# Reordering the mixture's first expert, the statistics, the source counts and the pair groups in a fused GNN and mixture kernel

**Profile.** How to read it: one execution, slowest core, us unless ns; L and a number is a source line. 1 busy time by engine, 2 the same in 40 slices (tenths; PEclk the granted TensorE clock), 3 DMA queues, 4 the chain that set the end, 5 groups by cost and what they waited for, 6 DMA issues and landing times. The chain is left out here.

```text
span 3377.7 us, 36033 instructions
## 1 busy us (share of the span) xinstructions
PE 2947.4 (87%) x8129; PEld 1273.4 (38%) x8129; DVE 2101.9 (62%) x3312; ACT 1848.4 (55%) x4924; POOL 1389.0 (41%) x1531
## 2 busy tenths in 40 slices
PE   3988887899998799998799999699999999969888
PEld 1322333333334333334333333344444544434334
DVE  7888864888884699885588887544555131251121
ACT  4666644899994799994799996322222211100010
POOL 5777740777770577772377774001111000020000
PEclk9999998999999999999899999898999889989955
DMA  6777751777771677772477775101000101000000
GB/s 202 210 211 210 211 144 35 242 207 207 210 210 34 206 210 210 210 207 77 160 210 205 210 210 172 44 0 28 16 16 16 64 13 37 25 28 0 5 27 4
DMA packets 153436, 417.44 MB, mean 124 GB/s; under 512 B 38038, under 2 KB 46689, under 8 KB 152934
## 3 DMA queue, kind: packets, MB, share of 16 engines
q0 software_dynamic: 109632, 358.78, 36.6%
q1 hardware_dynamic: 42265, 53.83, 5.1%
q10 hardware_dynamic: 1338, 2.62, 0.2%
HBM read 393.76 MB, written 16.75 MB: 122 GB/s over the span
## 5 line engine op out<-in xcount | busy, mean ns | idle before, releaser
L696 POOL DMA_INDIRECT gathered_rows<-node_table,src_i x1368 | 1295.4, 947 | 737.9 <-DMA node_table<-xe 308.1
L962 PE MATMUL sum_ps<-gathered_rows,one_hot_dst 128*128 128x512 f32 x2736 | 1335.8, 607 | 100.7 <-DVE gathered_rows L725 42.5
L725 DVE SCALAR_TENSOR_TENSOR gathered_rows<-we_ps,weight_neg,gathered_rows 128x512 f32<-128x512 f32 x1368 | 975.5, 746 | 171.2 <-DMA gathered_rows<-node_table,src_i 114.3
L962 PEld LDWEIGHTS sum_ps<-gathered_rows,one_hot_dst 128*128 128x128 f32 x2736 | 482.1, 190 | 614.6 <-issue 544.4
L885 ACT ACTIVATE dst_distance<-iota_dst,dst_neg 128x128 f32<-128x128 f32 x1368 | 528.0, 386 | 0.0
L870 ACT ACTIVATE hT<-iota_src_odd,pair_src_neg 128x1251 bf16<-128x1251 int16 x360 | 478.5, 1329 | 89.0 <-PE mm_ps L1070 88.4
L737 DVE TENSOR_TENSOR agg<-sum_ps,agg 125x512 f32 x684 | 468.2, 684 | 75.8 <-PEq L965 70.9
L893 ACT ACTIVATE one_hot_dst<-dst_distance 128x128 f32<-128x128 f32 x1368 | 406.2, 297 | 147.5 <-PE sum_ps L962 142.3
L1070 PE MATMUL mm_ps<-hT 128*128 128x417 bf16 x1080 | 250.6, 340 | 78.0 <-PE sum_ps L962 20.0
L1070 PEld LDWEIGHTS mm_ps<-hT 128*128 128x128 bf16 x1080 | 81.0, 96 | 397.4 <-issue 160.7
L1766 DVE SCALAR_TENSOR_TENSOR x_nodes<-out_ps,gate,x_nodes 125x512 f32<-125x512 f32 x80 | 60.1, 751 | 212.0 <-PE out_ps L1676 212.0
(11 more groups left out here) (308 smaller groups left out, 2547.6 us busy)
## 6 DMA issues: line engine op xcount, KB each, us to landing
gathered_rows<-node_table,src_i POOLq DMA_INDIRECT x1368, 3.7
node_table<-xe SPq DMA_DIRECT2D x40, 256.0 KB, 2.0
gine_w<-in_L_gnn_W SPq DMA_DIRECT2D x8, 1024.0 KB, 15.8
moe_w<-in_L_ffn_W SPq DMA_DIRECT2D x16, 512.0 KB, 4.4
pair_sums<-sums_of_pairs SPq DMA_DIRECT2D x1, 3127.5 KB, 10.8
pair_sums_in<-pair_sums SPq DMA_DIRECT2D x1, 3127.5 KB, 12.1
q_and_peak<-qT SPq DMA_DIRECT2D x8, 312.5 KB, 3.3
k_and_one<-kT SPq DMA_DIRECT2D x8, 312.5 KB, 4.4
```

The costliest lines, as they stand in the source:

```text
L696: gp.indirect_dma_start(out=rowsb[:, s, :], out_offset=None, in_=k.node_table[:, :], in_offset=bass.IndirectOffsetOnAxis(ap=k.src_i[:, t:t ...
L725: vec.scalar_tensor_tensor(rowsb[:, s, :], we_ps[:], k.weight_neg[:, t:t + 1], rowsb[:, s, :], ALU.mult, ALU.max).then_inc(mixed, 1)
L962: pe.matmul(sum_ps[g % BANKS][:], hot[:, s, :], rowsb[:, s, :], start=(j == 0), stop=(j == TG - 1)).then_inc(slot_free, 1)
```

**Starting point.**

| what | value |
|---|---|
| median of the timed runs | 3380.38 us |
| the profiled execution's own time | 3379.42 us |
| its span | 3377.7 us |
| PE busy | 2947.4 us, 87% |
| DVE busy | 2101.9 us, 62% |
| ACT busy | 1848.4 us, 55% |
| POOL busy | 1389.0 us, 41% |
| mean granted TensorE clock | 0.943 |

**Task.**

```python
x0 = x
for l in range(4):                                  # GINE layers
    m = relu(x[src] + edge_weight @ We[l] + be[l])
    agg = segment_sum(m, dst)
    h = batchnorm(((1 + eps[l]) * x + agg) @ W1[l] + b1[l])
    x = relu(relu(h) @ W2[l] + b2[l])
x = x0 + x
...                                                 # attention, 8 heads, gives y (1250 x 512)
gate = softmax(y @ gate_W + gate_b)                 # 8 experts
hid = gelu(einsum('bnd,edf->bnef', y, W1) + b1)     # 256 hidden per expert
eo = einsum('bnef,efd->bned', hid, W2) + b2
x = x + einsum('bned,bne->bnd', eo, gate)           # the mixture
z = layernorm(x)
sums = segment_sum((z @ wn)[dst], src)              # neighbour mean
counts = segment_sum(ones, src)
x = x + z @ wc + sums / counts[:, None] + bias
...                                                 # a small unit on the normed rows
```

**Modification.** Five things are done. The starts of the pair groups are spread over 165 groups of each gather loop and not 171. The mixture's hardware loops over experts become plain code without the copy of the bias b1, and PE does the first expert's hidden layer before it turns the gate and multiplies by b2; ACT does the exponential and the copies of the turned gate behind the first expert's Gelus, and DVE unpacks `pairs` before it adds the b2 products. POOL sums `pairs` over the blocks during the mixture. DVE takes the statistics of each block of x behind its add in the last expert. In the neighbour mean, PE turns a chunk of blocks as soon as its blocks are normalised, and POOL adds the bias, block by block.

```diff
-    PAIR_AT = [i * NG // GPL for i in range(GPL)]
+    PAIR_AT = [i * (NG - 6) // GPL for i in range(GPL)]
...
-        centred, b1_set = S("centred"), S("b1_set")
+        centred, stats_set, edges_steps = S("centred"), S("stats5_set"), S("edges_of_steps")
...
-                with sp.Fori(0, EXPERTS // 2) as q:
-                    for h in range(2):
-
-                        sp.wait_ge(expert_free, 2 * q + h + 1)
-                        sp.dma_start(w1[:, h], a["L0_ffn_W1"].rearrange("e (c p) n -> p (e c) n", p=P)
-                                     [:, ds((2 * q + h) * KC, KC), :]).then_inc(expert_loaded[h], 16)
-                        sp.dma_start(w2[:, h], a["L0_ffn_W2"].rearrange("e (c p) n -> p (e c) n", p=P)
-                                     [:, ds((2 * q + h) * FC, FC), :]).then_inc(expert_loaded[h], 16)
+                for e in range(EXPERTS):
+                    if e >= 2:
+                        sp.wait_ge(expert_free, e - 1)
+                    sp.dma_start(w1[:, e % 2], weights(a["L0_ffn_W1"][e])).then_inc(expert_loaded[e % 2], 16)
+                    sp.dma_start(w2[:, e % 2], weights(a["L0_ffn_W2"][e])).then_inc(expert_loaded[e % 2], 16)
...
-                pe.wait_ge(gate_set, 1)
-                for b in range(NB):
-                    if b >= 4:
-                        pe.wait_ge(gateT_set, b // 4)
-                    last = pe.transpose(tr_ps[(b // 4) % 2][0:EXPERTS, (b % 4) * NP:(b % 4 + 1) * NP],
-                                        gate[:, b, :], k.ident[0:NP, 0:NP])
-                    if b % 4 == 3 or b == NB - 1:
-                        last.then_inc(gate_turned, 1)
-                pe.wait_ge(gateT_set, NCH)
-                for b in range(NB):
-                    if b >= 3:
-                        pe.wait_ge(added, b - 2)
-                    pe.matmul(out_ps[b % 3][0:NP, :], gateT[:, b * NP:(b + 1) * NP], b2[:], start=True, stop=True
-                              ).then_inc(out_ready, 1)
-                with pe.Fori(0, EXPERTS // 2) as q:
-                    for h in range(2):
-                        e = 2 * q + h
-                        pe.wait_ge(expert_loaded[h], 32 * (q + 1))
-                        for n, (kind, at) in enumerate(ITEMS):
-                            if kind == "out" and at == 0:
-                                pe.wait_ge(hid_set, (e + 1) * HID)
-                            (hidden if kind == "hidden" else outward)(e, h, at)
-                        pe.wait_ge(out_ready, NB + (e + 1) * NB)
-                        pe.sem_inc(expert_free, 1)
+                def gate_and_b2():
+
+                    pe.wait_ge(gate_set, 1)
+                    for b in range(NB):
+                        if b >= 4:
+                            pe.wait_ge(gateT_set, b // 4)
+                        last = pe.transpose(tr_ps[(b // 4) % 2][0:EXPERTS, (b % 4) * NP:(b % 4 + 1) * NP],
+                                            gate[:, b, :], k.ident[0:NP, 0:NP])
+                        if b % 4 == 3 or b == NB - 1:
+                            last.then_inc(gate_turned, 1)
+                    pe.wait_ge(gateT_set, NCH)
+                    for b in range(NB):
+                        if b >= 3:
+                            pe.wait_ge(added, b - 2)
+                        pe.matmul(out_ps[b % 3][0:NP, :], gateT[:, b * NP:(b + 1) * NP], b2[:], start=True, stop=True
+                                  ).then_inc(out_ready, 1)
+
+                for e in range(EXPERTS):
+                    pe.wait_ge(expert_loaded[e % 2], 32 * (e // 2 + 1))
+                    for j in range(HID):
+                        hidden(e, e % 2, j)
+                    if e == 0:
+                        gate_and_b2()
+                    pe.wait_ge(hid_set, (e + 1) * HID)
+                    for b in range(NB):
+                        outward(e, e % 2, b)
+                    pe.wait_ge(out_ready, NB + (e + 1) * NB)
+                    pe.sem_inc(expert_free, 1)
...
-                act.wait_ge(centred, 1)
-                act.activation(gate[:], gate[:], ACT.Exp).then_inc(gate_exp, 1)
-                for n, (b0, nb) in enumerate(COLS):
-                    act.wait_ge(gate_turned, n + 1)
-                    act.activation(gateT[:, b0 * NP:(b0 + nb) * NP], tr_ps[n % 2][0:EXPERTS, 0:nb * NP], ACT.Copy
-                                   ).then_inc(gateT_set, 1)
-                with act.Fori(0, EXPERTS // 2) as q:
-                    for h in range(2):
-                        e = 2 * q + h
-                        act.activation(b1_now[:, h, :], b1[:, ds(e, 1), :].rearrange("p e c -> p (e c)"), ACT.Copy
-                                       ).then_inc(b1_set, 1)
-                        act.wait_ge(b1_set, e + 1)
-                        for j in range(HID):
-                            ci, m = divmod(j, FC)
-                            b0, nb = COLS[ci]
-                            act.wait_ge(hid_ready, e * HID + j + 1)
-                            act.activation(hidT[:, h, m, b0 * NP:(b0 + nb) * NP], mm_ps[j % 2][:, 0:nb * NP],
-                                           ACT.Gelu_apprx_tanh, bias=b1_now[:, h, m:m + 1]).then_inc(hid_set, 1)
+                for e in range(EXPERTS):
+                    for j in range(HID):
+                        ci, m = divmod(j, FC)
+                        b0, nb = COLS[ci]
+                        act.wait_ge(hid_ready, e * HID + j + 1)
+                        if e == 0 and j == 0:
+                            act.wait_ge(gate_loaded, 64)
+                        act.activation(hidT[:, e % 2, m, b0 * NP:(b0 + nb) * NP], mm_ps[j % 2][:, 0:nb * NP],
+                                       ACT.Gelu_apprx_tanh, bias=b1[:, e, m:m + 1]).then_inc(hid_set, 1)
+                    if e == 0:
+                        act.wait_ge(centred, 1)
+                        act.activation(gate[:], gate[:], ACT.Exp).then_inc(gate_exp, 1)
+                        for n, (b0, nb) in enumerate(COLS):
+                            act.wait_ge(gate_turned, n + 1)
+                            act.activation(gateT[:, b0 * NP:(b0 + nb) * NP], tr_ps[n % 2][0:EXPERTS, 0:nb * NP],
+                                           ACT.Copy).then_inc(gateT_set, 1)
...
                 vec.sem_inc(gate_set, 1)
-                for b in range(NB):
-                    vec.wait_ge(out_ready, b + 1)
-                    vec.tensor_tensor(k.x[:, b, :], k.x[:, b, :], out_ps[b % 3][0:NP, :], ALU.add).then_inc(added, 1)
-
                 vec.wait_ge(pairs_loaded, 16)
                 for b in range(NB):
                     vec.tensor_copy(k.pairs[:, b, 0:1], pair_sums[0:NP, b, 0:1]).then_inc(pairs_set, 1)
                     vec.tensor_tensor(k.pairs[:, b, 1:NW], pair_sums[0:NP, b, 1:NW], pair_sums[0:NP, b, 0:NW - 1],
                                       ALU.subtract).then_inc(pairs_set, 1)
-                with vec.Fori(0, EXPERTS // 2) as q:
-                    for h in range(2):
-                        e = 2 * q + h
-                        for n, (kind, b) in enumerate(ITEMS):
-                            if kind == "out":
-                                vec.wait_ge(out_ready, NB + e * NB + b + 1)
-
-                                vec.wait_ge(added, e * NB + b + 1)
-                                vec.scalar_tensor_tensor(k.x[:, b, :], out_ps[b % 3][0:NP, :], gate[:, b, ds(e, 1)],
-                                                         k.x[:, b, :], ALU.mult, ALU.add).then_inc(added, 1)
+                for b in range(NB):
+                    vec.wait_ge(out_ready, b + 1)
+                    vec.tensor_tensor(k.x[:, b, :], k.x[:, b, :], out_ps[b % 3][0:NP, :], ALU.add).then_inc(added, 1)
+                for e in range(EXPERTS):
+                    for b in range(NB):
+                        vec.wait_ge(out_ready, NB + e * NB + b + 1)
+
+                        vec.wait_ge(added, e * NB + b + 1)
+                        vec.scalar_tensor_tensor(k.x[:, b, :], out_ps[b % 3][0:NP, :], gate[:, b, e:e + 1],
+                                                 k.x[:, b, :], ALU.mult, ALU.add).then_inc(added, 1)
+                        if e == EXPERTS - 1:
+                            vec.wait_ge(added, NB * (e + 1) + b + 1)
+                            vec.bn_stats(k.stats5[:, b, :], k.x[:, b, :]).then_inc(stats_set, 1)
+                vec.wait_ge(stats_set, NB)
                 vec.wait_ge(added, NB * (EXPERTS + 1))
                 vec.wait_ge(pairs_set, 2 * NB)
+
+            @block.gpsimd
+            def _(gp):
+                ch = Chain(gp, edges_steps)
+                for d in range(1, NB):
+                    gp.wait_ge(pairs_set, 2 * d + 2)
+                    ch.step(gp.tensor_tensor(k.edges_of[:], k.pairs[:, 0, :] if d == 1 else k.edges_of[:],
+                                             k.pairs[:, d, :], ALU.add))
...
                 @block.gpsimd
                 def _(gp):
-
-                    ch = Chain(gp, pool_steps)
```

(56 more changed lines are left out.)

**Outcome.** New time over old: 1.0039, so close to no change.

The changed kernel takes 3395.72 us (median of seven runs, 3387.14 to 3398.75) against 3380.93 us of the kernel before (seven runs). The ratio is 1.0039 with a 95% interval of 1.0027 to 1.005: slower by about 13 us, where 3363 us was forecast. (The ratios in this document go by all executions and not by the two medians, which lie 14.8 us apart.) The profiled execution took 3398.75 us, the longest of the seven; its span is 3397.0 us, its mean granted clock 0.940.

The account below looks back on a forecast made before the run. Each changed stage has its own limit: PE is busy almost throughout the mixture, POOL's gathers pace the gather loops. Norm -21, gate +11, gather loops -6, hardware loops -1 sum to -17, so 3363 us, range 3353 to 3373.

Parts of the forecast that it names:

- the norm: Norm behind the last expert: statistics (6.0 us) and slowed normalisations (13.7 us) leave the path, 21 us off.
- the gate: Gate with b2 in the mixture: exposed softmax, b2 at half clock and a stall cost 11 us with the clock.
- the gather loops: Gather loops: last pair add and its matmuls moved out of the tail, about 2 us in each of three layers, 6 off.
- the hardware loops: Dropping the hardware loops gives 1 us.
- 6 us of stall: In b2: DVE unpacks pairs (14.3 us) before adding b2's blocks, three PSUM banks hold three blocks; about 6 us.
- way to no gain: POOL's sums slow DVE's adds, ACT falls behind in denser loops by 5 us a layer: 3388 us; within 0.2%, chance 0.09.
- The first expert ahead of b2: Mixture: exponential behind ACT's last Gelu leaves softmax and turns (about 7 us) exposed; b2 again at half clock, 17 us.

**Why the prediction was wrong.**

The forecast was 3363 us, from four terms: 21 us off at the norm, 11 us more at the gate, 6 us off in the gather loops, 1 us off for the hardware loops. Measured were 3395.72 us against 3380.93. In the traces the norm gave its 21.3 us, but the gate cost 25.6 us and not 11, the gather loops 7.8 us more and not 6 less, and attention, which no edit touches, 6.8 us.

**The main cause.** The changed kernel is 13 us slower (ratio 1.0039), and the largest part of the loss is how two parts of it meet in the mixture: DVE unpacks the pair counts before it adds b2's products, with POOL summing the same counts beside it. The ten unpacks took 30.6 us and not 14.3, three PSUM banks held three blocks of b2, and PE stood still for 21.5 us. With the unpack moved into DVE's idle time beside the first expert's hidden layer, and POOL behind it, the wait was gone, and the kernel took 3373.93 us (ratio 0.9981), faster than before. Holding back POOL alone brought the unpacks to 1.45 us each, the wait to 5.3 us and the kernel to 3381.57 us (ratio 0.9994). The second part is the store of the pair sums, which ran into the last gathers: held back alone, it left the kernel at 3383.81 us (ratio 1.0013).

**The gate, right in kind and wrong in size.** The prediction saw that DVE would unpack ahead of adding b2's blocks, with three banks to hold them, and gave it 6 us of stall. The step that failed is the length of the unpack: it took 14.3 us, from a trace in which POOL was idle beside it, and put POOL's new place beside the unpack at nothing. The same prediction read from that trace that ten normalisations on DVE took 18.36 us beside POOL and about 4.6 without, and used that only for what the change removes from the norm. It feared the same effect for DVE's adds, in its way to no gain, but did not apply it to the unpack. The adds turned out not to suffer: they took 0.69 us beside POOL. The price of the whole stretch, from the last matmul of y to the last hidden matmul, was 25.6 us in the traces (24 with the 1.6 us that the stretch of y gained) and not 11; with POOL held back the difference to before was 9.3 us (314.3 against 305.0), close to the forecast 11. So the missing 14 to 16 us go with POOL beside the unpack. The prediction also gave the first expert's hidden layer 23 us and so put the second matmuls of the kernel before at 2737 us, where the trace has 2734.2; the 3 us stand on both sides of its comparison and do not change the 11.

The Trainium skill has a rule for this in "SBUF — State Buffer", under "Who interferes with whom": a DVE instruction with two SBUF inputs contends with a GpSimd instruction that reads SBUF, and one with at most one SBUF input outside the 2-port modes does not. The traces agree: 3.6 to 4.0 us against 1.45 for the unpack with its two SBUF inputs, 0.69 us unchanged for the add from PSUM.

**The first expert ahead of b2.** The prediction held that the move would leave the softmax exposed, since ACT does the exponential behind its last Gelu, and that b2 would still run at half clock. Both happened: with the unpack out of the way b2 took 17.42 us again. The runs show no gain of the move to set against the rest. With both repairs the kernel took 3365.98 us with the move and 3363.54 us without it, a difference that the runs do not separate.

**The gather loops, wrong in sign.** The prediction took 2 us off each of three layers for pair work moved out of the tail. The last pair add did move, from 2087.10 to 2076.56, but the loop did not end sooner: with the store of the pair sums held back the last loop took 442.8 us against 441.9 before the change, and the first two, which no store follows, took 443.0 and 442.4 us in the changed kernel against 441.7 and 441.8. So the tail was not on the path to the next stage, and a loop with the denser groups took 0.5 to 2 us more. And the prediction did not ask what the earlier add would start. The store of the pair sums waits only for it, so 3.1 MB went out at 2078.11, when gathers had still to land; PE waited 4.3 us for one tile, fell to half clock, and the loop took 449.0 us. Holding the store back took off 6.2 us in the loop. With the pair groups alone put back the kernel took 3379.62 us (ratio 0.9997).

**The norm, right.** The prediction took 21 us off for statistics done in the last expert and normalisations without POOL beside them, and 56.3 became 35.0 us from the last hidden matmul to the first one with wn: the ten normalisations took 4.7 us and the statistics went into the gaps of the last expert. No run undid this part alone, so the traces show its size and not how it splits. It is the gain that both repairs, the unpack moved and the store held back, let through: with them the kernel takes 3365.98 us (ratio 0.9958). That this is near the forecast 3363 is chance: the gate's stretch then costs 1.8 us and not 11, and the gather loops give nothing and not 6.

**What stays open.** In two of eight traces, one of them the changed kernel's, a stretch of attention ran at half clock and cost about 6 to 7 us, of which y behind it gave back some 2, though no edit touches attention. With POOL held back ten executions of one kernel fell into two groups 10 us apart, with mean clocks of 0.945 to 0.947 and 0.941 to 0.942; such a stretch would go the same way but costs less than that, and only an execution of the faster group has a trace. The kernel before spread too, from 3377.32 to 3386.61 us in 31 executions. With the store held back, and with the pair groups put back, ten executions each spread over 7.3 and 3.4 us, and neither trace had it. Why the stretch comes in some executions was not tried. It may be part of why undoing the pair groups' move gained about 14 us where the loops explain about 9. The 1 us for the hardware loops was not tried alone either.

**What to carry to other kernels.**

Before work is moved beside another engine, look in the trace for a pair of instructions that already slowed each other, compare the kinds and places of their operands with the ones that will now meet, and price the move with the slowed duration. When an engine's queue gets a long job ahead of the one that frees PSUM banks, count the banks: PE runs that many blocks on and then waits for the whole rest of the job. And when something is finished sooner, look for the transfer that its semaphore starts, and for what else the DMA engines have to deliver at that moment.

**What the hardware showed that was not expected.**

POOL and DVE slowed each other in one pairing and not in another: DVE's subtraction with both inputs in SBUF took 3.6 to 4.0 us beside POOL's sum and 1.45 alone, and POOL's sum 3.6 us against 2.6; DVE's add with one input in PSUM took 0.69 us either way. One tensor input is not by itself enough to be spared: the normalisation, which reads one block from SBUF and writes to SBUF, took 1.84 us beside POOL's sums in the kernel before and 0.47 us in the changed kernel, where POOL was idle. The slow unpacks fit the two engines taking turns: the fourth began at 2733.37 us, POOL's first sum ended at 2736.06, and the unpack ended 1.33 us behind that, about its time alone.

PE's work did not tell where attention's clock fell. In the changed kernel PE was busy 2.59 of the 4 us ahead of the fall; with POOL held back it was busy 2.58 of 4 us at the same place, and the clock stayed at 1.00. At half clock PE stayed busy, 8.00 of 8 us in the changed kernel, and the clock was back at full about 17 us after it fell.
